# A four-layer attention and mixture-of-experts network: a wait moved ahead of the row loads, and another order of weaving stages

### Which function is being tuned?

```python
# layer 0, feed-forward: top-1 experts on the normed rows
h1 = gelu(xe @ W1[e] + b1[e]);  y = h1 @ W2[e] + b2[e]
# layer 0, attention: linear attention, q and k through elu + 1 and rotation
# layer 3, attention: three gates and a softmax of 16 heads over 256 rows
normed = layernorm(x, ln1_g, ln1_b)
r = normed @ Wr + br                       # halt and alpha gates
alpha, halt = sigmoid(r[..., 0:1]), sigmoid(r[..., 1:2] + step_bias[step])
ssm_out = ssm(normed, ...)                 # x and z products, conv of 4 taps, silu(xc) * sigmoid(z) @ Wout
attn_out = softmax(q @ k.T * HD ** -0.5) @ v @ Wout * sigmoid(normed @ Wgate)
blended = ls1 * ((1 - alpha) * ssm_out + alpha * attn_out)
# layer 3, feed-forward: top-2 experts on RMS-normed rows
top_v, top_i = top_k(t @ gate_w + gate_b, 2)
```

### What does the change do?

In `GeluExperts` SyncE waits for all three sources before its first load, where it waited for the first alone; the other engines, which waited for two, wait for the three. In layer 3 the gates move from the first to the third place of the stages woven together.

```diff
-    def __init__(self, n, xs, ys, sent, sources, weights1, weights2, b1, b2, gain, bias, route):
-        self.xs, self.ys, self.sent, self.sources, self.w1, self.w2, self.route = xs, ys, sent, sources, weights1, weights2, route
+    def __init__(self, n, xs, ys, sources, weights1, weights2, b1, b2, gain, bias, route):
+        self.xs, self.ys, self.sources, self.w1, self.w2, self.route = xs, ys, sources, weights1, weights2, route
...
     def sp(self):
         sp = self.sync
-        sp.wait_ge(*self.sent)
+        for s in self.sources:
+            sp.wait_ge(*s)
         for n in range(self.TILES):
...
-    experts = GeluExperts(n, n.xs[0], n.ys[0], sent.done(), [route.tiles.at(1), features.kv.at(3)], n.w0["w1"], n.w0["w2"], n.w0["b1"],
+    experts = GeluExperts(n, n.xs[0], n.ys[0], [sent.done(), route.tiles.at(1), features.kv.at(3)], n.w0["w1"], n.w0["w2"], n.w0["b1"],
...
-    n.run(Later(gates, 3), parts, route, Later(FirstMaxima(n), 7))
+    n.run(parts, route, Later(gates, 3), Later(FirstMaxima(n), 7))
```

### What did one profiled run look like?

The page is one execution under the profiler, slowest core; times in us unless marked ns, Lnnn a source line. Parts: engine busy times, 40 slices in busy tenths (PEclk is TensorE's granted clock), DMA queues, the critical chain, the costliest instruction groups (busy, mean ns, idle before and its releaser), DMA issues. The chain is left out here.

```text
span 921.0 us, 14463 instructions
## 1 busy us (share of the span) xinstructions
PE 692.4 (75%) x4255; PEld 516.3 (56%) x4255; DVE 595.3 (65%) x1590; ACT 399.3 (43%) x990; POOL 292.5 (32%) x303
## 2 busy tenths in 40 slices
PE   4999866743979379328986988999976677749991
PEld 2999834632767248327875674656544444426560
DVE  4797487538688611286667567889947665636685
ACT  3201334534735123164444446767756333326660
POOL 1373143540000265300100002445410555665552
PEclk9999878865799779768997899999997699969996
DMA  9991001220100140319008431222100122112515
GB/s 286 244 281 77 1 27 44 68 69 0 47 0 1 11 47 9 93 51 391 1 1 156 124 86 34 75 78 73 53 25 17 48 61 60 57 54 57 163 58 141
DMA packets 79564, 72.97 MB, mean 79 GB/s; under 512 B 9618, under 2 KB 73885, under 8 KB 78977
## 3 DMA queue, kind: packets, MB, share of 16 engines
q1 hardware_dynamic: 68000, 57.56, 23.3%
q0 software_dynamic: 7072, 12.40, 5.2%
q10 hardware_dynamic: 4416, 2.10, 0.9%
HBM read 42.85 MB, written 27.46 MB: 76 GB/s over the span
## 5 line engine op out<-in xcount | busy, mean ns | idle before, releaser
L3493 POOL DMA_INDIRECT ys<-work,back_to x78 | 78.9, 1011 | 83.7 <-DVE work L3452 38.0
L3336 PE MATMUL banks<-weights,work 128*128 x156 | 91.6, 673 | 7.8 <-issue 6.2
L2535 DVE TENSOR_REDUCE work<-banks 128x2 f32<-128x512 f32 x128 | 83.5, 683 | 14.4 <-PE banks L2526 13.1
L3349 PEld LDWEIGHTS banks<-consts,work 128*128 128x128 f32 x156 | 21.8, 155 | 79.4 <-issue 52.5
L3359 PE MATMUL banks<-weights,work 128*128 x312 | 54.8, 303 | 5.4 <-DVE work L3452 3.2
L3349 PE MATMUL banks<-consts,work 128*128 128x128 f32 x156 | 34.3, 305 | 32.1 <-DVE work L3441 15.5
L816 POOL DMA_INDIRECT xs<-t,idx x48 | 49.1, 1023 | 28.7 <-DMA ys<-work,back_to 15.4
L2526 PE MATMUL banks<-work 96*128 96x256 bf16 x256 | 49.3, 277 | 9.1 <-DVE work L2535 6.0
L1196 POOL DMA_INDIRECT g<-rows,back_to x16 | 15.3, 958 | 120.4 <-DVE back_to L1922 115.8
L3359 PEld LDWEIGHTS banks<-weights,work 128*128 128x128 f32 x312 | 46.2, 213 | 8.1 <-issue 7.7
L2939 PE MATMUL banks<-work 99*128 99x256 bf16 x256 | 48.7, 275 | 1.7 <-issue 1.6
(11 more groups left out here) (508 smaller groups left out, 1946.1 us busy)
## 6 DMA issues: line engine op xcount, KB each, us to landing
weights<-in_w SPq DMA_DIRECT2D x1, 6668.0 KB, 19.6
weights<-in_w SPq DMA_DIRECT2D x1, 4569.5 KB, 33.8
work<-xs SPq DMA_DIRECT2D x62, 64.5 KB
weights<-in_r SPq DMA_DIRECT2D x1, 2950.5 KB, 26.5
xs<-zero SPq DMA_DIRECT2D x1, 2600.0 KB, 26.1
xs<-zero SPq DMA_DIRECT2D x1, 2580.0 KB, 33.5
work<-xs SPq DMA_DIRECT2D x39, 65.0 KB
weights<-in_w SPq DMA_DIRECT2D x1, 2124.5 KB, 12.1
```

What stands on the lines that cost most here:

```text
L2535: v.tensor_reduce(self.mxb[:, 2 * h:2 * h + 2], self.n.bank(bank).rearrange("p (r n) -> p r n", r=2), AX, ALU.max, negate=True).then_inc(* ...
L3336: pe.matmul(self.mid(t), self.hT[t % 4], w1[:, bass.ds(off * 4, 512)], start=True, stop=True).then_inc(*self.prod1.up())
L3349: ins = pe.transpose(self.mid(m)[:, 128 * f:128 * f + 128], self.ha[m % 4][:, 128 * f:128 * f + 128], self.c["ident"])
L3493: g.indirect_dma_start(ys[:, :], bass.IndirectOffsetOnAxis(ap=n.back_to[:, t:t + 1], axis=0), self.yb[t % self.RETURNS], None, bounds_chec ...
```

### What were the times without the change?

| | us |
|---|---|
| median of 3 runs | 922.29 |
| lowest, highest | 918.86, 924.58 |
| the profiled execution's own time | 922.29 |
| its span | 921.0 |
| PE busy | 692.4 (75%) |
| DVE busy | 595.3 (65%) |
| ACT busy | 399.3 (43%) |
| POOL busy | 292.5 (32%) |

### What was expected?

In both changed stretches an order or a wait, not an engine's rate, was taken to set the time. 922.3 us plus 3 for layer 0's loads and 3 for layer 3's opening gave 928.3; predicted 928 us, range 921 to 934.

### What happened to the run time?

Slower: a run takes 1.2% more time than it did.

| | before | after |
|---|---|---|
| median, us | 921.82 (11 runs) | 931.81 (11 runs) |
| lowest to highest | 911.97 to 925.91 | 924.84 to 937.99 |
| the profiled execution's own time | 922.29 | 925.11 |
| its span | 921.0 | 923.8 |
| PE busy | 692.4 | 694.9 |

The ratio after to before is 1.0115, 95% interval 1.0088 to 1.0144: 8 to 13 us slower. No busy time of the table differs by more than 2.5 us. The profiled execution of after (925.11 us) is a short one of its kind, and it reaches layer 3 5.4 us ahead of the one before, so the stretches are compared from a mark of their own: the start of the first q product of the parts (L2588), 497.28 us before and 491.85 us after.

What follows compares the result with a forecast made beforehand.

Steps and rivals of the forecast that it cites:

- within 1%: Whole kernel: its time stays within 1% of before, chance 0.68; slower by over 1% had 0.27, faster 0.05.
- the 3 of layer 3: Opening of layer 3: parts and route ahead of gates in each round cost 3 us in all, lasting through the gates.
- The loads behind kv: Layer 0's experts: first loads wait for kv too, adding one issue and one landing before the first transpose; 2 to 4 us, taken as 3.
- The prefix products ahead of the halt products: Layer 3's opening, TensorE: prefix product waits for VectorE's top-2 chain ahead of the halt products; x products start 2.3 us later.
- In later rounds each gates step also follows a parts step: Layer 3, later rounds: parts step (0.9 us TensorE, 1.4 VectorE) precedes each gates step, part formerly hidden behind the sigmoid.
- The other side: Layer 3: parts first brings k_parts writes 6 us forward, gates follow; stretch gains 6 us, first loss shrinks to 2, time 918 us.

### Why was the prediction right, and too low?

The prediction was 928 us, 6 over before, with a range of 921 to 934; the median is 931.81, 10 over before. The direction and the range hold; "within 1%", which had the chance of 0.68, missed by a narrow line (ratio 1.0115). The range holds in part by luck: of the 6 us that were forecast, 3 stood for a wait in layer 0 that the whole kernel does not show, and the 3 of layer 3 are near 10. With 3 us for layer 3 alone the forecast would have been 925.

**The main cause.** The new weaving order of layer 3's opening costs the time: moved alone it took the kernel from 920.52 to 930.17 us (ratio 1.0104, 1.0076 to 1.0132). What costs the most is a wait for a store. The parts of q and k are stored to DRAM through a ring of three buffers, and in the new order ScalarE meets its wait for a k_parts store ahead of the rows of the gates' first quarter instead of behind them, so TensorE, which needs the rows, stands 4.97 us. A second new wait stands ahead of it: TensorE idles 2.54 us for VectorE's top-2 chain ahead of the route's prefix products, with the gates' products behind them. A ring of four buffers, which takes away this wait for a store (and an earlier one of 4.94 us that ScalarE meets at the copy of part 3, counted from 0) and leaves the wait for the top-2 chain, brought the new order back to the time of before: ratio 1.0009 (0.9974 to 1.0043), 917.26 us, where the old order with four buffers took 916.79. So by the whole kernel's time nearly all of the loss goes with the ring's waits, and none can be told for the top-2 wait. In the traces, counted from the first q product of the parts to the first product of the softmax, the new order costs 7.2 us with three buffers (70.7 against 63.5) and 3.3 with four (63.2 against 59.9): a good half goes with the store's wait. What stays, 3.3 us, is about what the top-2 wait delays the gates' first x products by (3.4 us with three buffers, 4.0 with four); that it is the same time was not tested by itself. With parts alone ahead of the gates the kernel lost 4.3 us (ratio 1.0047, 1.0011 to 1.0083), with the route alone ahead 5.1 (1.0049, 1.0010 to 1.0089). ScalarE's order is not the cause by itself: with the new order on all engines but ScalarE the kernel still took 929.27 us (ratio 1.0082, 1.0043 to 1.0121).

**The loads behind kv: the mechanism held, 3 us was too much.** In layer 0, where SyncE now waits for kv before it loads the experts' rows, the prediction added one issue and one landing between the last kv and the first transpose, 3 us. The gap grew from 0.27 to 2.17 us, 1.9 us. It had taken the landing from reads and writes of k_parts at 4.4 to 4.6 us, which are other transfers. The load's time from issue to use was 1.91 us. The Trainium skill's page "DMA: Bandwidth & Descriptors", section "Anatomy of one DMA — SWDGE (gpsimd) path", gives about 2.0 us as the fixed cost of a GpSimd transfer; this one is of SyncE's queue, and 1.9 us lies close to it. Whether these 1.9 us reach the end is open: with the changed wait alone the kernel took 921.79 us beside 920.52 (ratio 0.9993, 0.9958 to 1.0028), and a change of 2 us lies within that interval.

**The prefix products ahead of the halt products: right, a little low.** In layer 3's first rounds the prediction had TensorE wait till VectorE's chain ends, then do the prefix and 6.1 us of halt products, and the x products start 2.3 us later. They started 3.4 us later (18.9 against 15.5 us after the first q product), and the halt products took 6.24. Most of the 1.1 us between is the parts step behind the halt products: it was put at 0.9 us and took 1.91, after as before, at a granted clock of 0.50.

**"In later rounds each gates step also follows a parts step": the step that failed.** The prediction took 3 us for all of layer 3, 2.3 of it for the first rounds, so 0.7 for this; at the softmax's start it is 3.5 (6.9 less the 3.4 of the first x products). It priced the parts step by its work, 0.9 us on TensorE and 1.4 on VectorE. The step's price is its wait. Before, ScalarE stood 3.85 us for a store until 528.69 us, and in that time TensorE made the second quarter's x products; the next sigmoid then started 1.5 us after the store's end. After, the rows (2.5 us with the copies ahead of them), the x products and their sigmoid all come after that end, and the sigmoid starts 8.0 us behind it (524.19 to 532.19). The prediction named that very store, as the reason for a possible gain, and not as a wait that work was hiding under. The Trainium skill's page "PSUM — Partial Sum Buffer", section "Engine vs sequencer instructions", says that ScalarE's, VectorE's and GpSimd's queues are strict FIFO; the trace agrees: the rows' inputs, out products made at 518.83 to 519.99 us, lay ready for over 5 us behind a copy that needed a store.

**The other side did not come.** The prediction's way to 918 us was that parts first would bring the k_parts writes 6 us forward. The fifth part's copy did come sooner, 19.2 instead of 21.9 us after the first q product, but the store that mattered ended at 32.3 instead of 31.4. VectorE's next parts step stood 5.92 us for the halt products, now last in the round, and SyncE's loads and stores followed it: the store of part 3 (counted from 0) stands on SyncE's queue behind twelve loads of q_parts and k_parts, which ended at 522.31 us before (25.0 after the first q product) and 517.95 after (26.1).

**What stays open.** At the softmax's start the trace is 6.9 us behind, and the medians differ by 10. The softmax itself (L2939) took 120.3 us before and 122.9 after, but 123.4 in the kernel whose layer 3 was left as it was, at a granted clock of 0.99, 0.95 and 0.97; such traces cannot place the remaining 3 us. Nor does the gain of 3.6 us that four buffers bring the old order by the softmax's start show in its time (ratio 0.9996, 0.9958 to 1.0033).

### What carries over to other kernels?

When segments of several stages are woven into one program order for each engine, price a segment by the wait at its head, not by its busy time: put the one that waits for a transfer behind those whose inputs are ready, and look for what the engines now do in the shadow of that wait before moving it. Where the order has to work around a wait for a store in a ring, one more buffer can take the order's cost away: here the new order's ratio to before fell from 1.0104 to 1.0009, while the old order gained nothing from it that could be told. An order change is better split by stage than by engine: engines of unlike orders wait for each other too, so such a run does not give one engine's share (with the new order on ScalarE alone the kernel lost 13.6 us, with it on all others 8.8, where the change itself lost 9.7).

### What did the runs show of the hardware?

TensorE's clock added to the wait. The view by windows has the busy time of each engine, with the count of instructions, and the granted clock (PEclk). After: the idle stretch, the x products behind it, and what follows:

```profile
521.70:526.70 5.00, 0.04 (x1) 0.00 (x0) 1.29 (x2) 2.31 (x7) 0.00 (x0) 1.00 0.38 100
526.70:532.10 5.40, 5.40 (x15) 3.82 (x16) 1.29 (x2) 1.65 (x4) 0.00 (x0) 0.68 0.46 116
532.10:536.90 4.80, 3.82 (x28) 2.74 (x28) 3.95 (x7) 2.40 (x4) 0.00 (x0) 1.00 0.50 140
```

The same products before, with TensorE busy ahead of them:

```profile
524.40:528.00 3.60, 3.59 (x15) 2.83 (x16) 0.00 (x0) 0.44 (x1) 0.00 (x0) 1.00 0.50 142
```

Behind 5 us of idle time the granted clock fell from 1.00 (2.4 GHz) to a mean of 0.68, part of the stretch at the lower level (1.2 GHz), and the products took 5.4 us instead of 3.6, 1.8 us on the path. With parts alone ahead they took 6.6 us at 0.53. The Trainium skill's page "TensorE: Matmul & The Clock Gate", section "What's actually happening", says that the throttled clock is the default and activity releases it; the trace agrees for this idle stretch.

The halt products, 32 of two columns each, ran at the lower level although TensorE counts as busy throughout, right behind router products at 1.00. Before:

```profile
499.40:503.00 3.60, 3.58 (x33) 3.60 (x33) 1.98 (x3) 1.29 (x3) 0.00 (x0) 1.00 1.18 181
...
503.90:510.20 6.30, 6.30 (x34) 6.27 (x32) 3.19 (x12) 1.11 (x2) 0.21 (x2) 0.55 0.90 237
```

The same 32 products took 3.7 us at 0.97 in the kernel with parts alone ahead and 4.3 at 0.83 with the route alone ahead. So a group of small products can differ by 2.6 us between kernels by the clock alone, and a full busy share does not tell that the clock is at its higher level.
